# A hybrid layer's two expert stages: Silu straight from PSUM, the cap fused with the router's share, ranking on shifted logits, and unnormalised weights

**Profiler page.** How to read it: one execution, slowest core, us unless ns; L and a number is a source line. 1 busy time by engine, 2 the same in 40 slices (tenths; PEclk the granted TensorE clock), 3 DMA queues, 4 the chain that set the end, 5 groups by cost and what they waited for, 6 DMA issues and landing times. The chain is left out here.

```text
span 130.4 us, 2415 instructions; the slowest of 8 cores (125.5 to 130.4 us)
## 1 busy us (share of the span) xinstructions
PE 113.5 (87%) x924; PEld 104.0 (80%) x924; DVE 81.9 (63%) x237; ACT 52.2 (40%) x114; POOL 44.2 (34%) x63
## 2 busy tenths in 40 slices
PE   0397959999999999999986979797999979797992
PEld 0385949988999998998774979676999968797882
DVE  0456099899292927444669628996608884369981
ACT  2212169322457931236136219692027101167900
POOL 6131583595830040003901500372306141103550
PEclk9999999999999999999999689999999999999999
DMA  3832997000000000000000000000000000000001
GB/s 66 100 103 116 378 340 279 13 0 0 0 0 5 0 0 5 0 0 3 0 5 0 0 0 5 3 0 3 0 5 0 0 0 0 0 5 0 0 0 40
DMA packets 2221, 4.80 MB, mean 37 GB/s; under 512 B 393, under 2 KB 1057, under 8 KB 2082
## 3 DMA queue, kind: packets, MB, share of 16 engines
q1 hardware_dynamic: 1760, 4.42, 10.9%
q10 hardware_dynamic: 450, 0.23, 0.6%
HBM read 4.52 MB, written 0.13 MB: 36 GB/s over the span
## 5 line engine op out<-in xcount | busy, mean ns | idle before, releaser
L1177 PE MATMUL stateEven<-WxT 128*128 128x256 f32 x118 | 17.3, 304 | 0.0
L440 POOL TENSOR_TENSOR xc<-xc,xs 128x512 f32<-128x512 f32 (+1 forms) x8 | 9.3, 1168 | 19.6 <-ACT xs L636 17.9
L1177 PEld LDWEIGHTS stateEven<-WxT 128*128 128x128 f32 x118 | 15.9, 207 | 0.1
L1099 PE MATMUL convA<-WxT,hT 128*128 128x256 f32 x84 | 13.9, 315 | 1.6 <-DVE hT L722 1.6
L1099 PEld LDWEIGHTS convA<-WxT,hT 128*128 128x128 f32 x84 | 12.3, 213 | 2.1 <-DVE hT L722 1.9
L342 POOL TENSOR_TENSOR lr<-lv,minus_half 128x1 f32<-128x1 f32 (+1 forms) x10 | 7.5, 747 | 16.5 <-DVE lv L901 8.5
L702 DVE BATCH_NORM_STATS2 bst<-x 128x6 f32<-128x128 f32 x16 | 3.5, 280 | 6.2 <-DMA x<-in_x 6.2
L716 DVE TENSOR_SCALAR h<-x,mv,lr 128x128 f32<-128x128 f32 x16 | 6.7, 480 | 0.1
L1177 PE MATMUL stateEven<-ident 128*128 128x128 f32 x28 | 6.7, 432 | 0.0
L834 DVE TENSOR_TENSOR xs<-xc,dec 128x512 f32<-128x512 f32 x6 | 4.0, 686 | 4.1 <-ACT xc L556 4.1
L556 ACT ACTIVATE xc<-xc 128x512 f32<-128x512 f32 x7 | 4.2, 622 | 5.6 <-DVE xc L749 5.6
(11 more groups left out here) (308 smaller groups left out, 289.8 us busy)
## 6 DMA issues: line engine op xcount, KB each, us to landing
x<-in_x SPq DMA_DIRECT2D x4, 256.0 KB, 9.5
gu_raw<-in_gu SPq DMA_DIRECT2D x1, 1024.0 KB, 13.5
wzbc<-in_wzbc SPq DMA_DIRECT2D x1, 640.0 KB, 11.2
rows<-in_rows SPq DMA_DIRECT2D x1, 536.0 KB, 12.3
wdn<-in_dn SPq DMA_DIRECT2D x1, 512.0 KB, 12.3
attw<-in_att SPq DMA_DIRECT2D x1, 256.0 KB, 11.2
wx<-in_wx SPq DMA_DIRECT2D x1, 128.0 KB, 6.4
conv_bias<-in_bias ACTq DMA_DIRECT2D x1, 128.0 KB, 9.1
```

The lines of the kernel that those rows point to most:

```text
L440: pool.tensor_tensor(up[:, e, :], up[:, e, :], gl[:, e, :], ALU.mult).then_inc(ug_ready, 1)
L1099: ins = pe.matmul(dst, left(a), right(b), start=start and n == 0, stop=stop and n == 2, skip_group_check=shared_bank)
L1177: pe.matmul(pZ[0][:, 0:rows.shape[1]], weights, rows, start=True, stop=True)
```

**Timings so far.**

- median of 3 runs: 132.59 us (132.08 to 133.23)
- span of the profiled execution, core 2: 130.4 us
- around the span, against the median: 2.2 us
- spans of the eight cores: 125.5 to 130.4 us
- busy: TensorE, VectorE, ScalarE, GpSimd: 113.5, 81.9, 52.2, 44.2 us

**Task.**

```
logits = flat @ router_weight.T + router_bias            # 8 experts
scores = jax.nn.softmax(logits, axis=-1)
topk_vals, topk_idx = jax.lax.top_k(scores, 2)           # w: scores of the best two, else 0
gu = jnp.einsum('th,ehf->tef', flat, gate_up_proj) + gate_up_bias
gate = jnp.minimum(gu[..., :I], 7.0)
up = jnp.clip(gu[..., I:], -7.0, 7.0)
glu = gate * jax.nn.sigmoid(gate * 1.702)
act = (up + 1.0) * glu
down = jnp.einsum('tei,eih->teh', act, down_proj) + down_bias
out = jnp.einsum('teh,te->th', down, w)
```

**Patch.**

- The Silu is taken straight from PSUM, with the bias times 1.702 (`guba`, made once early on) in the activation: two instructions of 256 columns per pair, written to `gl`. The cap comes behind it, as a minimum with the Silu of the limit (`GLU_CAP`), in the same instruction that multiplies with the share (`shared`, into `gs`). `gm` and its caps are gone.
- The ups of pairs 0 and 2 are brought out by VectorE (`capped`: bias and 1 added, upper bound), those of pairs 1 and 3 by ScalarE (`raised`) and clipped on both sides by GpSimd. A new `joined` on VectorE applies the lower bound and multiplies with `gs` to give `av`. GpSimd's multiplications are gone.
- The rank comes from differences of the shifted logits, ahead of the Exp's result. ScalarE takes the Exp twice, to `ex` and to the rounded high part; VectorE makes the low part, and both are multiplied with the choice in one instruction. The weights aren't normalised; the inverse of 1.702 times the row's sum is made beside and multiplied in with the residual at the end.
- The last join is split by token tile, and the down products of pair 3 wait for each half by itself.
- TensorE's order is gates 0, ups 0, gates 1, the turning of the weights, ups 1, gates 2, shares 0 and 1, ups 2, gates 3, ups 3, and then as before.

The lines added, with some that stay around them; lines taken out stand in the functions above, and "..." marks what is left out:

```diff
+RAISED = (1, 3)
+GLU_CAP = GLU_ALPHA * GLU_LIMIT / (1.0 + math.exp(-GLU_ALPHA * GLU_LIMIT))
...
+        guba = sb("guba", [P, 2 * E])
...
+        exr = sb("exr", [P, NOWN, 2, E], F32R)
+        sm = sb("sm", [P, 3, NOWN])
...
+        gs, gl = xs[:, 0:E, :], xs[:, E:2 * E, :]
...
+        gap = M[:, 0, 0:3 * NOWN, :].rearrange("p (n t) (i j) -> p n t i j", t=NOWN, j=E)
...
                 power(yrs[:, t:t + 1], yv[:, t:t + 1], 1, (yv_ready, yrs_ready), t + 1)
             def experts(f):
+                for n, q in enumerate(RAISED):
+                    e = slice(2 * q, 2 * q + 2)
+                    pool.wait_ge(raised_up, len(RAISED) * f + n + 1)
+                    pool.tensor_scalar(up[:, e, :], up[:, e, :], GLU_LIMIT + 1.0, 1.0 - GLU_LIMIT, ALU.min,
+                                       ALU.max).then_inc(clip_ready, 1)
...
+                    ins.then_inc(raised_up, 1)
                 def gated(q):
+                    act.wait_ge(gate_psum, NQ * f + q + 1)
+                    for e in (2 * q, 2 * q + 1):
+                        ins = act.activation(gl[:, e, :], pT[q % 2][:, (e % 2) * TOK:(e % 2 + 1) * TOK], ACT.Silu,
+                                             bias=guba[:, 2 * e:2 * e + 1], scale=GLU_ALPHA)
+                    ins.then_inc(gl_ready, 1)
...
                     act.wait_ge(gub_made, 1)
                 act.wait_ge(lg_shift, f + 1)
+                act.activation(ex[:, :, :], lg[:, :, :], ACT.Exp)
+                act.activation(exr[:, :, HI, :], lg[:, :, :], ACT.Exp).then_inc(ex_ready, 1)
                 act.preload_act_table(ACT.Silu)
                 gated(0)
+                gated(1)
                 act.wait_ge(wT_psum, f + 1)
                 copy(wT[:, :], pS[0:2 * E, 0:TOK], wT_ready)
+                raised(1)
+                gated(2)
+                gated(3)
+                raised(3)
...
+            dve.tensor_scalar(guba[:, :], col("gub"), GLU_ALPHA, None, ALU.mult)
...
                 def capped(q):
+                    dve.wait_ge(up_psum, NQ * f + q + 1)
                     for e in (2 * q, 2 * q + 1):
+                        ins = dve.tensor_scalar(up[:, e, :], pX[q % 2][:, (e % 2) * TOK:(e % 2 + 1) * TOK],
+                                                gub1[:, 2 * e + 1:2 * e + 2], GLU_LIMIT + 1.0, ALU.add, ALU.min)
+                    ins.then_inc(capped_up, 1)
+                def shared(q):
...
+                    dve.wait_ge(gl_ready, NQ * f + q + 1)
+                    dve.wait_ge(wbc_psum, NQ * f + q + 1)
+                    dve.scalar_tensor_tensor(gs[:, e, :].rearrange("p e l -> p (e l)"),
+                                             gl[:, e, :].rearrange("p e l -> p (e l)"), GLU_CAP,
+                                             [pX[2], pZ[0]][q % 2][:, :], ALU.min, ALU.mult).then_inc(gs_ready, 1)
+                def joined(q, part, done):
                     e = slice(2 * q, 2 * q + 2)
+                    if q in RAISED:
+                        dve.wait_ge(clip_ready, len(RAISED) * f + RAISED.index(q) + 1)
+                    else:
+                        dve.wait_ge(capped_up, (NQ - len(RAISED)) * f + q // 2 + 1)
+                    dve.wait_ge(gs_ready, NQ * f + q + 1)
+                    dve.scalar_tensor_tensor(av[:, e, part], up[:, e, part], 1.0 - GLU_LIMIT, gs[:, e, part], ALU.max,
+                                             ALU.mult).then_inc(done, 1)
                 dve.wait_ge(lg_psum, f + 1)
                 logits = pZ[1][:, 0:NOWN * E].rearrange("p (t e) -> p t e", e=E)
                 link(dve.tensor_reduce(mx[:, :], logits, AX_X, ALU.max))
                 dve.tensor_tensor(lg[:, :, :], logits, mx[:, :].unsqueeze(2).to_broadcast([P, NOWN, E]),
                                   ALU.subtract).then_inc(lg_shift, 1)
+                def flat(n):
+                    return gap[:, n, :, :, :].rearrange("p t i j -> p (t i j)")
+                dve.wait_ge(lg_shift, f + 1)
+                link(dve.tensor_tensor(gap[:, 0, :, :, :], lg[:, :, :].unsqueeze(2).to_broadcast([P, NOWN, E, E]),
+                                       lg[:, :, :].unsqueeze(3).to_broadcast([P, NOWN, E, E]), ALU.subtract))
+                link(dve.scalar_tensor_tensor(
+                    flat(1).rearrange("p (t k) -> p t k", t=NOWN), flat(0).rearrange("p (t k) -> p t k", t=NOWN), 0.0,
+                    earlier[:, :, :].rearrange("p i j -> p (i j)").unsqueeze(1).to_broadcast([P, NOWN, E * E]),
+                    ALU.is_equal, ALU.mult))
+                link(dve.scalar_tensor_tensor(flat(2), flat(0), 0.0, flat(1), ALU.is_gt, ALU.add))
+                link(dve.tensor_reduce(rank[:, :, :], gap[:, 2, :, :, :], AX_X, ALU.add))
+                chosen = mark(dve.tensor_scalar(rank[:, :, :], rank[:, :, :], 1.5, None, ALU.is_lt))
+                dve.wait_ge(ex_ready, f + 1)
+                rest_made = mark(dve.tensor_tensor(exr[:, :, LO, :], ex[:, :, :], exr[:, :, HI, :].bitcast(F32),
+                                                   ALU.subtract))
+                dve.wait_ge(dve_step, max(chosen, rest_made))
+                dve.tensor_tensor(wp[:, :, :, :], exr[:, :, :, :].bitcast(F32),
+                                  rank[:, :, :].unsqueeze(2).to_broadcast([P, NOWN, 2, E]), ALU.mult).then_inc(wp_ready, 1)
                 capped(0)
+                link(dve.tensor_reduce(sm[:, 0, :], ex[:, :, :], AX_X, ALU.add))
+                link(dve.tensor_scalar(sm[:, 1, :], sm[:, 0, :], GLU_ALPHA, None, ALU.mult))
+                inverse = mark(dve.reciprocal(sm[:, 2, :], sm[:, 1, :]))
+                both = slice(0, TOK)
+                shared(0)
+                joined(0, both, av_ready)
+                capped(2)
+                shared(1)
+                joined(1, both, av_ready)
+                shared(2)
+                joined(2, both, av_ready)
+                shared(3)
+                joined(3, slice(0, P), av_ready)
+                joined(3, slice(P, TOK), av_ready)
                 dve.wait_ge(dve_step, inverse)
...
                     dve.wait_ge(down_done, NOWN * f + t + 1)
+                    ins = dve.scalar_tensor_tensor(xk[:, 2 * f + 1, t, :], [pZ[1], pS][t][:, 0:DM], sm[:, 2, t:t + 1],
+                                                   xk[:, 2 * f, t, :], ALU.mult, ALU.add)
                     if f:
                         ins.then_inc(xk_ready, 1)
...
+                def gates(q):
+                    if f == 0 and q % 2 == 0:
                         pe.wait_ge(gu_made, 1 + q // 2)
                     if q >= 2:
+                        pe.wait_ge(gl_ready, NQ * f + q - 1)
                     for e in (2 * q, 2 * q + 1):
                         ins = product(pT[q % 2][:, (e % 2) * TOK:(e % 2 + 1) * TOK], lambda a: wgu[:, a, e, 0:F],
                                       lambda a: xnT[:, a, :])
                     ins.then_inc(gate_psum, 1)
+                def ups(q):
+                    if q == 2:
+                        pe.wait_ge(capped_up, (NQ - len(RAISED)) * f + 1)
+                    if q == 3:
+                        pe.wait_ge(raised_up, len(RAISED) * f + 1)
                     for e in (2 * q, 2 * q + 1):
                         ins = product(pX[q % 2][:, (e % 2) * TOK:(e % 2 + 1) * TOK], lambda a: wgu[:, a, e, F:],
...
                 def share(q):
                     if q >= 2:
+                        pe.wait_ge(gs_ready, NQ * f + q - 1)
                     for e in (2 * q, 2 * q + 1):
...
+                def down(q, t):
+                    for e in (2 * q, 2 * q + 1):
+                        ins = pe.matmul([pZ[1], pS][t][:, 0:DM], av[:, e, t * P:(t + 1) * P], wdn[:, e, :],
+                                        start=False, stop=e == E - 1)
+                    if q == NQ - 1:
+                        ins.then_inc(down_done, 1)
+                gates(0)
+                ups(0)
+                gates(1)
                 pe.wait_ge(wp_ready, f + 1)
                 for t in range(NOWN):
                     ins = turned(pS[0:2 * E, t * P:(t + 1) * P], wp[:, t, :, :].rearrange("p a e -> p (a e)").bitcast(F32))
                 ins.then_inc(wT_psum, 1)
+                ups(1)
+                gates(2)
                 pe.wait_ge(wT_ready, f + 1)
                 pe.wait_ge(sel_made, 1)
                 share(0)
                 share(1)
+                ups(2)
+                gates(3)
+                ups(3)
                 pe.wait_ge(db2_made, 1)
                 for t in range(NOWN):
                     pe.matmul([pZ[1], pS][t][:, 0:DM], wT[:, t * P:(t + 1) * P].bitcast(F32), db2[:, :], start=True,
                               stop=False)
                 share(2)
                 pe.wait_ge(dn_in, 16)
+                for q in range(NQ - 1):
+                    pe.wait_ge(av_ready, (NQ + 1) * f + q + 1)
+                    if q == 1:
+                        share(3)
+                    for t in range(NOWN):
+                        down(q, t)
+                for t in range(NOWN):
```

(37 more changed lines are left out.)

88 lines of the change are left out of this document (3 added, 85 removed).

**Estimate beforehand.** No single engine bounds the kernel; what counts is the chain from shifted logits to last down products, twice. Savings of 2.2 + 1.5 - 0.06 = 3.6 us take the median from 132.59 to 129.0, range 127.9 to 131.9.

**Outcome.** Run time went down by 2.9%.

| | before | after |
|---|---|---|
| median | 132.67 us (132.08 to 133.23, 5 runs) | 128.88 us (127.97 to 130.29, 5 runs) |
| ratio | | 0.9705, 95% interval 0.9624 to 0.9787 |
| span of the profiled execution | 130.4 us, core 2 | 127.2 us, core 5 |
| first stage: lg to first share, to last down products | 6.67, 12.71 us | 3.79, 11.00 us |
| last stage: the same | 6.50, 11.92 us | 3.80, 10.97 us |

The account below looks back on a forecast made before the run.

Parts of the forecast that it names:

- sign of being wrong at the root: First share not 2.5 us or more sooner after lg, or something other than VectorE last before the down products.
- Weights 3.0 us sooner: Ranking on shifted logits, without waiting for the Exp, would have the first stage's weights ready at 80.1 instead of 83.10.
- First share 2.8 us sooner: In the first stage the first share would be issued at 82.07 instead of 84.87, 2.80 us sooner.
- What is late next: ScalarE: ScalarE's second Exp, table load and Silus of pairs 0 and 1 would hold the weights' lift until 81.65 to 82.02.
- 1.1 us of slack: Time the ranking was said to have to spare before ScalarE's lift of the turned weights.
- VectorE carries it alone: From first share to last down products, VectorE's nine steps would take 6.6 us, giving back 0.6 of the 2.8.
- The half joins, 0.3 per stage: Splitting pair 3's join by token tile would let tile 0 go 0.33 us ahead, worth 0.3 per stage.
- Rival C: Fused VectorE operations cost 0.06 us more each, 0.5 a stage: 130.0 us; its two ends lie within the forecast's 0.78.
- GpSimd's clips, 0.8 us: Each GpSimd clip of the ups of pairs 1 and 3 would take 0.8 us, with 1.79 as the far end.
- The collision of the joins in the prediction's own sum: Clips would delay pair 0's join from 84.09 to about 84.15 and cost pair 2's join some 0.05 us.
- The sum, 3.6 us: First stage 2.2 plus last stage 1.5, less 0.06 for the final residual join: span 126.8, median 129.0 us.
- Rival B: TensorE's waits in the changed stages bring its clock to 1.2 GHz: 2.6 us a stage, 134.2 us; chance 0.05.

Follow-up runs that it names:

- e7: Changed kernel with ScalarE's lift of the turned weights ahead of the Silu of pair 1: first share 3.79 us in both stages, stages 11.00 and 10.97.
- e5: Changed kernel with the old ranking, one Exp and plain residual addition: first share at 4.25 and 4.20 us, stages 11.47 and 11.38.
- e1: Changed kernel with the last join of pair 3 in one piece, both tiles' down products behind it: stages 11.27 and 10.97 us.
- e2: Changed kernel without the four down bias products, the biases missing from its output: stages 11.01 and 10.64 us.
- e8: Changed kernel with pair 3's share in the gates' bank, right behind pair 2's share and ahead of the down bias: stages 11.00 and 10.63 us.
- e4: Changed kernel with every GpSimd clip issued twice, the first into a dead tile: stages 11.00 and 11.36 us.
- e12: Kernel before, run again unedited: last stage 13.15, 12.85 and 13.11 us on cores 2, 3 and 7 instead of 11.92; first stage 13.48 on core 3.
- e6: Kernel before with only the ranking changed to the new one: first share at 6.12 and 6.05 us, stages 12.14 and 11.45.
- e3: Changed kernel with one more 512-column VectorE product, to a dead tile, between pair 1's join and pair 2's share: stages 11.65 and 11.65 us.
- e11: Changed kernel with later turning, earlier lift, both late shares together, pair 2's ups on ScalarE and GpSimd: 127.99 us, ratio 0.9631 to the kernel before.

**Why the prediction was right, and where it was wrong.**

The time lies in the forecast's range. The mechanism was right up to the weights and wrong from there on in what is last. The prediction's own sign of being wrong at the root, something other than VectorE last before the down products, is there: in the last stage that is TensorE, 0.39 us behind VectorE.

- **Weights 3.0 us sooner**: right, 2.9. They come 1.98 behind lg, forecast 1.9; each operation was within 0.02 of the duration taken for it.
- **First share 2.8 us sooner**: right in the number (2.88 in the first stage), wrong in the reason. "What is late next: ScalarE" failed. The lift is done 0.08 before the share is issued, but with the lift 0.7 sooner the share doesn't move (e7), and delaying the weights by 0.46 delays the share by as much (e5). The weights stand in TensorE's own queue, between gates 1 and ups 1; a wait for them holds everything behind. What I had called 1.1 us of slack was none.
- **From the first share, "VectorE carries it alone", 6.6 us**: this step failed, by 0.5 to 0.6 a stage (7.21 and 7.17), and it is the term of the sum that was mis-sized. I had put TensorE's groups at their steady issue interval, without the five changes between products of 16 and of 128 weight rows behind the first share, 0.2 each; steady, they come to the 6.2 that would have left VectorE last. VectorE was short too, but less: a join starts 0.79 and not 0.72 after the share product that it waits for. With that VectorE is at 10.6 behind lg in the last stage, TensorE at 11.0 (e1, e2, e8). In the first stage VectorE had in addition a wait of 0.37 at its join of pair 2, and is level with TensorE; the earlier trace rows show such a wait of 0.47 at L1017, and the sum had nothing for it.
- **The half joins, 0.3 per stage**: 0.27 in the first stage, nothing in the last (e1), since TensorE is the later there.
- **Rival C, the price of the fused operations**: it did not come. A fused cap and share or a join took 0.67 to 0.69, as the plain product did (0.69). What was dearer is only the wait between them, the 0.07 above.
- **GpSimd's clips, 0.8 us**: 0.61 for pair 1, 0.68 and 0.69 for pair 3. The upper end of 1.79, from full proportion to a 128-element row, was far off; the row with the many elements was the better guide. The collision with joins is real (e4), and the change escapes it by 0.07 us.
- **The collision of the joins in the prediction's own sum**: clip 1 was over before join 0. Clip 3, at 85.39 to 86.07, met the last 0.21 us of join 1 and took 0.68 instead of 0.61; the rest of it fell beside a product that reads PSUM. VectorE paid for none.
- **The sum, 3.6 us**: the stages gave 1.72 + 0.87 = 2.6. The residual addition in the first stage cost nothing, as forecast. The median came out 3.8 lower all the same. So the forecast's 129.0 was met by luck: the stages gave 1.0 us less than forecast, and 1.2 us came from outside the sum.
- **Rival B**: it had the sign wrong. I had one profiled execution, where the clock was whole in both stages on all eight cores, and asked only if the new arrangement could bring a fall. A second one of the kernel before had a fall on three of eight cores, 0.8 to 1.2 us each.

What is shown is that such falls happen with the old arrangement and weren't seen in 88 cores of the new one, and that cores at full clock differ by what the stages do. That the falls are the remaining 1.2 us isn't shown, and two things speak against it. First, in the two executions that have them, they didn't set the time: in e12 core 5, with no fall behind lg of the first stage, has a span of 131.1 us, as long as core 3 with two of them, and in e6 core 4, with none, is the slowest at 127.8. Second, the six falls cost 6.4 us on 24 cores, under 0.3 a core, while the difference in mean clock (0.009) times the slope of span over clock within each kernel (70 to 83 us per unit) is about 0.7 us, so most of that difference would lie elsewhere. An obvious rival is chance ahead of the stages, in work that both kernels share: of the 3.2 us between the slowest cores of the first two profiled executions, 0.66 lie ahead of lg of the first stage (78.20 against 77.54). So the cause of the 1.2 us stays open. Nor is it shown which wait of the old stage brings the falls.

**What to carry to other kernels.**

When an engine's queue is emptied of a wait, ask what the same queue holds next, with every change of kind in it, before calling another engine the bound: TensorE was packed, and a 16-row product between 128-row ones cost 0.6 us where it takes 0.2 among its like. A length measured on all cores between two instructions of the same program tells 0.05 us where the total can't tell 1, so make the lengths agree first and then ask what the total has beside. And before a kernel is taken as free of clock falls, read a second execution of it.

**What the hardware showed that I had not expected.**

- Between a product with 16 rows of weights and one with 128, in either direction, TensorE issues 0.2 us later (six times a stage, the first share's included; e8 saves two of them and gains until VectorE is the bound). The number of rows is what tells the groups apart: the down bias and the share, both with 16 rows, follow each other at 0.22, and turning the weights, with 16 columns but 128 rows, costs no change.
- A VectorE instruction with two SBUF operands and a GpSimd one hold each other, and 0.02 to 0.05 us decide who pays: 1.14 for a clip of 0.62, or 1.10 for a join of 0.69 (e4).
- A GpSimd operation with two constants on 128 by 512 took 0.61 us alone, less than half of a two-operand one (1.27 for the multiplication that it replaced).
- VectorE waits 0.47 us, 0.37 longer than elsewhere, at one instruction of the first stage, and that goes with the place in its queue and not with the instruction. It is the join of pair 2 in the changed kernel and L1017 in the kernel before, each the 188th record of VectorE in the trace (with its sequencer's waits), in twelve of the fourteen profiled executions and on all eight cores of each. In all 96 cases one packet of 8 KB on an instruction queue starts 0.62 to 0.96 us behind the start of that instruction. In e3 and e11, which have one instruction more or two fewer ahead of that join, there is no such wait. That points to VectorE being supplied with its next instructions there, but no run tests it.
